# Attention output projection computed as three products of f32r parts

### What is the reference?

```python
x = x + _L0_ffn_ref(_L0_cond_ref(x, cond_2048, Wq, Wo), W_router, W_sgate, Ws_gate_up, Ws_down, We_gate_up, We_down)

def _L0_cond_ref(x, mask, Wq, Wo):
    ...
    attn = jax.nn.softmax(logits, axis=-1)
    ctx = jnp.einsum('bhqk,bhkd->bhqd', attn, qh)
    ctx = ctx.transpose(0, 2, 1, 3).reshape(B, T, D)
    out = ctx @ Wo.T
    return jnp.transpose(out, (0, 2, 1))
```

### Which lines change?

The transposed weight is split once in each half into a high f32r part and the low rest, by GpSimd. The normalised context is written to a raw f32 buffer; ScalarE copies each half of it to a high f32r part, and the rest is subtracted in place (the first half by GpSimd, the second by VectorE). Each projection tile is then six f32r matmuls (high by high, high by low, low by high for both halves) in place of two f32 ones. The scaled q is likewise split in place, so that its own buffer goes away.

```diff
@@ buffers
-            qs = sb(att, "qs", [P, DC, T])
+            wo_hi, wo_lo = sb(att, "wo_hi", [P, DC, D], F32R), sb(att, "wo_lo", [P, DC, D], F32R)
...
-            ctxT = sb(att, "ctxT", [P, DC, T])
+            ctx_hi = sb(att, "ctx_hi", [P, DC, T], F32R)
+            with ExitStack() as raw:
+                ctx_raw = sb(raw, "ctx_raw", [P, DC, T])
+            ctx_lo = sb(att, "ctx_lo", [P, DC, T], F32R)
@@ GpSimd
+                def ctx_low(b):
+                    pool.wait_ge(chi_ok, 2 * b + 1)
+                    nc.gpsimd.tensor_tensor(ctx_lo[:, 0, :], ctx_raw[:, 0, :], ctx_hi[:, 0, :].bitcast(F32),
+                                            ALU.subtract).then_inc(clo_ok, 1)
+
+                def split_wo():
+                    nc.gpsimd.tensor_copy(wo_hi[:, :, :], woT[:, :, :]).then_inc(wo_ok, 1)
+                    pool.wait_ge(wo_ok, 2 * half + 1)
+                    nc.gpsimd.tensor_tensor(wo_lo[:, :, :], woT[:, :, :], wo_hi[:, :, :].bitcast(F32), ALU.subtract).then_inc(wo_ok, 1)
...
                     spread(UPB * (b - 1))
+                    if b == half * BH + 1:
+                        split_wo()
                     bias_of(b, True)
+                    ctx_low(b - 1)
                     spread(UPB * (b - 1) + 1)
@@ TensorE, out_projection(b, w)
-                if w % 2 == 0:
-                    pe.wait_ge(cn_done, 1 + UPB * (b + 1))
+                if w == 0:
+                    pe.wait_ge(wo_ok, 2 * (b // BH) + 2)
+                    pe.wait_ge(clo_ok, 2 * b + 1)
+                q_tile, o = slice(w * P, (w + 1) * P), M_BANK[:, (w % 2) * D:(w % 2 + 1) * D]
                 for c in range(DC):
-                    last = nc.tensor.matmul(M_BANK[:, (w % 2) * D:(w % 2 + 1) * D], ctxT[:, c, w * P:(w + 1) * P],
-                                            woT[:, c, :], start=(c == 0), stop=(c == DC - 1))
+                    if w == 0 and c == 1:
+                        pe.wait_ge(chi_ok, 2 * b + 2)
+                    nc.tensor.matmul(o, ctx_hi[:, c, q_tile], wo_hi[:, c, :], start=(c == 0), stop=False)
+                    nc.tensor.matmul(o, ctx_hi[:, c, q_tile], wo_lo[:, c, :], start=False, stop=False)
+                    if w == 0 and c == 1:
+                        pe.wait_ge(clo_ok, 2 * b + 2)
+                    last = nc.tensor.matmul(o, ctx_lo[:, c, q_tile], wo_hi[:, c, :], start=False, stop=(c == DC - 1))
@@ ScalarE
+            def ctx_high(b, c):
+                act.wait_ge(cn_done, 1 + UPB * b + c + 1)
+                nc.scalar.activation(ctx_hi[:, c, :], ctx_raw[:, c, :], ACT.Copy).then_inc(chi_ok, 1)
...
+                    if at == 3 and behind:
+                        ctx_high(before_b, 1)
...
                     if main:
                         exp_tile(m, s, 2)
+                    if at == 7 and main:
+                        ctx_high(2 * m + s // GPB, 0)
@@ VectorE
-                nc.vector.tensor_tensor(ctxT[:, c, :], C_BANK[:, :], rrT[:, :], ALU.mult).then_inc(cn_done, 1)
+                nc.vector.tensor_tensor(ctx_raw[:, c, :], C_BANK[:, :], rrT[:, :], ALU.mult).then_inc(cn_done, 1)
+
+            def ctx_low(b):
+                dve.wait_ge(chi_ok, 2 * b + 2)
+                nc.vector.tensor_tensor(ctx_lo[:, 1, :], ctx_raw[:, 1, :], ctx_hi[:, 1, :].bitcast(F32),
+                                        ALU.subtract).then_inc(clo_ok, 1)
...
                         logits(m, s, 0)
...
+                    if at == 3 and behind:
+                        ctx_low(before_b)
```

### What did one profiled run look like?

How to read it: one execution, slowest core, us unless ns; L and a number is a source line. 1 busy time by engine, 2 the same in 40 slices (tenths; PEclk the granted TensorE clock), 3 DMA queues, 4 the chain that set the end, 5 groups by cost and what they waited for, 6 DMA issues and landing times.

```text
span 2003.8 us, 36861 instructions
## 1 busy us (share of the span) xinstructions
PE 1947.9 (97%) x12780; PEld 1524.9 (76%) x12780; DVE 1122.8 (56%) x2309; ACT 924.8 (46%) x2034; POOL 358.0 (18%) x451
## 2 busy tenths in 40 slices
PE   7999999999999999999999999999999999999999
PEld 4666666688879999888766666667888799998887
DVE  5777777433334546534578777874333444564345
ACT  6888888421222334311168888873211233343111
POOL 3222220250000001112322222203400000011121
PEclk9999999999999999999999999999999999999999
DMA  5111200240113336412330000002301224363123
GB/s 185 44 44 45 84 2 33 84 147 29 44 39 115 121 123 207 143 42 69 126 116 7 7 12 7 2 33 102 130 29 44 70 95 150 120 215 109 33 73 126
DMA packets 87498, 160.67 MB, mean 80 GB/s; under 512 B 6713, under 2 KB 38457, under 8 KB 87346
## 3 DMA queue, kind: packets, MB, share of 16 engines
q1 hardware_dynamic: 66434, 86.44, 13.4%
q0 software_dynamic: 20640, 71.71, 10.8%
q10 hardware_dynamic: 272, 0.52, 0.1%
HBM read 101.50 MB, written 57.15 MB: 79 GB/s over the span
## 4 chain that ended last, share of the span: by engine, by line
PE 87%; ACT 6%; issue 3%; DVE 3%; DMA 0%; DVEq 0%; SPq 0%; ACTq 0%
PE bank L568 9%; PE bank L619 8%; PE bank L620 8%; PE bank L621 8%; PE bank L555 5%; PE bank L792 5%; PE bank L794 5%; PE bank L793 5%; PE bank L636 4%; PE bank L638 4%; PE bank L637 4%; PE bank L585 4%; ACT probs L892 3%; PE bank L530 3%; PE bank L811 3%
## 5 line engine op out<-in xcount | busy, mean ns | idle before, releaser
L892 ACT ACTIVATE probs<-lneg,nmax 128x512 f32<-128x512 f32 x512 | 364.7, 719 | 47.8 <-PE bank L568 39.4
L1103 DVE CUSTOM_DVE_ANT_0 lneg<-bank,bias 128x512 f32<-128x512 f32 x512 | 325.4, 685 | 48.7 <-PE bank L555 41.6
L568 PEld LDWEIGHTS bank<-ident,probs 128*128 128x128 f32 x2048 | 221.4, 141 | 102.1 <-issue 53.3
L928 ACT ACTIVATE hid<-bank 128x512 f32<-128x512 f32 x88 | 52.7, 599 | 503.2 <-PE bank L621 491.5
L568 PE MATMUL bank<-ident,probs 128*128 128x128 f32 x2048 | 281.5, 281 | 1.5 <-DVE pT L1111 1.5
L619 PE MATMUL bank<-xt_hi,gu_hi 128*128 128x512 f32 x704 | 278.4, 395 | 0.0
L621 PE MATMUL bank<-xt_hi,gu_lo 128*128 128x512 f32 x704 | 278.1, 395 | 0.0
L620 PE MATMUL bank<-xt_lo,gu_hi 128*128 128x512 f32 x704 | 278.0, 395 | 0.0
L1151 DVE TENSOR_TENSOR hid<-bank,hid 128x512 f32<-128x512 f32 x88 | 60.9, 692 | 312.8 <-PE bank L621 308.5
L792 PE MATMUL bank<-gu_hi,xe_hi 128*128 128x352 f32 x584 | 195.1, 334 | 9.7 <-issue 6.4
L1111 DVE COPY pT<-bank 128x512 f32<-128x512 f32 x256 | 164.6, 685 | 59.4 <-PE bank L568 59.4
(11 more groups left out here) (160 smaller groups left out, 3201.2 us busy)
## 6 DMA issues: line engine op xcount, KB each, us to landing
raw_gu<-in_L_ffn_We_gate_up POOLq DMA_DIRECT2D x28, 704.0 KB, 5.8
xin<-rows SPq DMA_DIRECT2D x75, 256.0 KB, 2.6
rows<-ye SPq DMA_DIRECT2D x73, 256.0 KB, 2.0
rows<-filler SPq DMA_DIRECT2D x7, 1792.0 KB, 8.4
raw_dn<-in_L_ffn_We_down POOLq DMA_DIRECT2D x14, 512.0 KB, 4.5
out<-acc SPq DMA_DIRECT2D x7, 1024.0 KB, 4.4
acc<-in_x SPq DMA_DIRECT2D x6, 1024.0 KB, 8.0
raw_gu<-in_L_ffn_Ws_gate_up SPq DMA_DIRECT2D x8, 768.0 KB, 5.3
```

The lines of the kernel that those rows point to most:

```text
L568: last = nc.tensor.transpose(T_BANK[r % 2][:, k * P:(k + 1) * P], probs[:, r, k * P:(k + 1) * P], ident[:, :])
L892: nc.scalar.activation(probs[:, r, :], lneg[:, r, :], ACT.Exp, bias=nmax[:, n:n + 1], scale=-1.0, accum_out=rsum[:, n:n + 1]).then_inc(e_d ...
L1103: nc.vector.tensor_tensor_reduce(out=lneg[:, r, :], in0=S_BANK[r][:, :], in1=bias[:, s % TC, :], scale=-1.0, scalar=BIG, op0=ALU.add, op1= ...
```

### How fast was the old version?

| | before |
|---|---|
| median of 3 runs | 2004.05 us (2001.7 to 2004.92) |
| the profiled execution's own time | 2005.41 us |
| its span | 2003.8 us |
| PE busy | 1947.9 us (97%) |
| ACT busy | 924.8 us (46%) |
| DVE busy | 1122.8 us (56%) |
| POOL busy | 358.0 us (18%) |
| PE's share of the chain that ended last | 87% |

### What was predicted before the run?

TensorE was taken to set the attention stage's pace, ScalarE close behind. Per batch 0.3 + 0.25 - 0.52 came to about zero over 16 batches, plus about 0.5 us per half's end: 2004.5 us forecast, range 1994 to 2010.

### Faster or slower?

Slower: a run takes 0.57% more time than it did.

The change made the kernel slower: 2015.65 us (2012.72 to 2019.29) against 2004.03 us (2001.70 to 2004.92), a ratio of 1.0057 with a 95% interval of 1.0046 to 1.0068. The profiled execution took 2012.72 us, its span is 2011.1 us, 7.3 us more than before.

What follows compares the result with a forecast made beforehand.

Steps and rivals of the forecast that it cites:

- The first tile ends 0.3 us later: Attention, a batch's first projection tile: waiting for the context's copy and subtraction, it ends some 0.3 us later, not 0.26 earlier.
- The first copy costs about 0.25 us: Attention, ScalarE: copying the first context half (0.58 us) delays rrT past the q projection's start, costing TensorE about 0.25 us.
- A tile saves 0.26 us: Attention, TensorE: six products take 0.70 us against 0.96 now, saving 0.26 a tile; tiles two and three save 0.52 together.
- The fourth tile saves nothing: Attention, a batch's fourth projection tile: it stands ahead of a wait on ScalarE, so its cheaper products save nothing.
- The exposed end costs 0.5 us a half: End of each half's attention: the exposed last batch adds about 0.5 us.
- strongest way to slower: Attention: the first copy's 0.58 us stays whole on ScalarE's path every batch, 9 us, giving 2013 us; chance of slower 0.28.

### Why was the prediction wrong?

The prediction was 2004.5 us, no change, within 1994 to 2010 us; the kernel took 2015.65, 0.57% more than before. The main cause is the waits that the f32r split of the context brings, and not the projection's products: TensorE waits inside the first projection tile of a batch for ScalarE's copy and VectorE's subtraction, and ScalarE's copy of the first half (the first copy) holds up the start of the next batch. They lengthen the seven later batches of each half from 281.6 to 286.3 us, 9.4 us of the 11.6. With the products alone, without copies and subtractions, the kernel took 1998.5 us, 0.28% under before. With the copies kept, but the first copy and the first tile moved to later places, its seven batches ran as short as that (278.5 and 278.3 us).

Most mechanisms were named rightly, but the sum per batch failed in the size of each of its terms, all to the same side: +0.3 us for a later first tile, +0.25 for the first copy, -0.52 for two cheaper tiles, about zero. Measured it is +0.65 + 0.40 - 0.33, +0.72 us. (Its own terms with both ends add up to about 2005.5 us, not 2004.5; that decides nothing.)

- *The first tile ends 0.3 us later.* It was 0.65 (from the transposes ahead of it to the context products 2.54 us, 1.89 before). The prediction counted when the low part arrives, 1.11 us behind the tile's start; in the trace it is 1.33. The copy takes 0.62 and the subtraction 0.79 us where 0.58 and 0.68 were taken from other operations of that size, and the tile starts 0.20 us behind the second half of the context, 0.29 before. TensorE also stops twice, for the high part and for the low one, and the last product is followed by 0.31 us until the next work starts, where products in a row start 0.12 us apart. With the tile moved behind the last transposes of step 3, the step fell from 6.17 to 5.35 us.
- *The first copy costs about 0.25 us, because it delays rrT (the transposed reciprocals of the row sums) and with it the projection of q.* Batches are computed in pairs. In the second batch of a pair it went so: step 1 is 0.27 us longer, and the projection starts 0.06 us behind the end of rrT, 0.24 before. In the first batch of a pair it is 0.53 us, by a path that the prediction didn't look at: there VectorE's first logits pass waits for the last exponential of the step before, which the copy delays, and the scores of the next step wait for the logits. With the copy moved to step 1 both extras went. The copy stands ahead of the urgent exponential in ScalarE's program, and the exponential starts at 96.48 us, behind the copy of 95.96. The Trainium skill ("TensorE: Matmul & The Clock Gate", section "Architectural detail: the array is 16× 32×32, not 1× 128×128") calls ScalarE's and VectorE's queues strict FIFO. The trace agrees.
- *A tile saves 0.26 us, two tiles a batch 0.52.* It was 0.16 each. The spacing of 0.116 us for a product of 256 columns was right (0.12), but the first and the last product of a tile each take 0.21 us until the next start, where the kind of work changes; between two tiles in a row it is 0.11. A tile takes 0.89 us, not six times the spacing, 0.70; only because the transposes ahead of it hand over 0.09 us sooner is 0.16 us left of the saving.
- *The fourth tile saves nothing.* Right: step 5 is 5.95 us with either kernel.
- *The exposed end costs 0.5 us a half.* The chain itself adds about 0.1 us (18.7 us from the last scores to the router with TensorE's gaps there filled by products that nobody reads, 18.6 before). What it can bring besides wasn't foreseen: TensorE's clock falling to half, 1.2 GHz. Four kernels have the longer chain and its gaps: the change, the change with the first copy or the first tile moved, and with both moved. In their profiles the clock fell at the end of six of eight halves; in those of the kernel before, of the products alone and of two kernels with filled gaps, in none of eight. In one execution with both moves the end with a halved clock took 3.2 us more than the other. The Trainium skill ("TensorE: Matmul & The Clock Gate", section "What's actually happening") says that "the default state is throttled, and activity releases the throttle"; the traces agree, 0.84 of the clock in the end with gaps against 1.00 with the gaps filled.

The forecast's strongest way to slower, 2013 us from the first copy whole on ScalarE's path in every batch, came near in time by luck: the copy cost about 0.4 us a batch and not 0.58, and the larger share was the wait inside the first tile. The halved clock at the ends isn't needed for the loss. With the gaps filled the change still took 2015.4 us, and its profiled execution was 10.0 us longer than that of the kernel before, 9.3 of them in the fourteen later batches.

### What carries over to other kernels?

When a product on the busiest engine is made cheaper by splitting its operand, the split is a chain through other engines: put the product that needs the split last behind work that is ready, and the split's copies where their engine waits anyway. Here moving the first copy and the first tile to later places turned a loss of 11.6 us into none, and with TensorE's gaps at the ends of the attention filled by products that nobody reads the kernel was 0.23% under the one before. For a small group of matmuls, count the change of work at both ends as well as the spacing: a tile saved 0.16 us where six times the spacing promised 0.26. And before a difference of two profiles is put down to the change, compare the clock stage by stage: here the first batch and the experts' stage, with a fall in one profile and none in the other, hid some 4 us of the loss.

### What did the runs show of the hardware?

- A gain in steady batches can be undone where a stage ends: with the first copy and the first tile moved, 3.1 us were saved in the later batches of each half, and the time was level with the kernel before (2004.29 against 2004.21 us). With the gaps at the ends filled by products that nobody reads, the clock there was 1.00, the ends were 3.3 us shorter in the profile, and the time was 1999.83 against 2005.02 us.
- With half the clock the f32r products of the router were 0.43 us apart instead of 0.23, and those of the last tiles 0.21 instead of 0.12.
- The same f32 subtraction of 128x512 took 0.69 to 0.79 us on VectorE and 1.28 on GpSimd. In the profile of the change it took 0.78 to 0.79 in the twelve batches where a GpSimd tensor operation overlapped it by 0.23 or 0.24 us (as from 70.45 for 1.30 us), and 0.69 in the four where none did; that this is the cause wasn't tried.
